# Delta rule stage of a hybrid block: one straight program with changed engine orders, the weight split in two parts, and two products formed on GpSimd

**Trace summary.** One profiled execution on the slowest core, in us unless ns is written; L12 is line 12 of the kernel. 1 busy time (PEld: TensorE's weight loads), 2 busy tenths in 40 slices (PEclk: granted clock), 3 DMA queues, 4 the chain that ended last, 5 costly groups with the idle time before them and its releaser, 6 DMA issues. The chain is left out here.

```text
span 5107.6 us, 115745 instructions
## 1 busy us (share of the span) xinstructions
PE 4345.9 (85%) x46054; PEld 3512.6 (69%) x46054; DVE 3308.5 (65%) x6041; ACT 1936.2 (38%) x4093; POOL 1883.2 (37%) x2065
## 2 busy tenths in 40 slices
PE   4788888888888888888888888689998688699998
PEld 4677677677677677677677677577787344477777
DVE  3777777777777777777777778454555455354454
ACT  2444444444444444444444444222222233122222
POOL 1343444344354343444434434233332211133332
PEclk8888898888888888888888889699999789599999
DMA  1000000000000000000000000000000000000000
GB/s 37 4 10 8 4 10 8 4 10 8 4 10 8 4 10 8 4 10 8 4 10 2 10 2 2 30 17 26 26 15 17 1 1 1 30 27 16 27 15 17
DMA packets 20856, 59.67 MB, mean 12 GB/s; under 512 B 4176, under 2 KB 11216, under 8 KB 18128
## 3 DMA queue, kind: packets, MB, share of 16 engines
q1 hardware_dynamic: 20304, 52.09, 3.0%
HBM read 49.98 MB, written 2.10 MB: 10 GB/s over the span
## 5 line engine op out<-in xcount | busy, mean ns | idle before, releaser
L812 DVE SCALAR_TENSOR_TENSOR d_cv<-d_raw,d_tabk,d_cv 128x512 f32<-128x512 f32 x768 | 689.6, 898 | 85.8 <-ACT d_cv L720 67.7
L995 POOL TENSOR_TENSOR d_bh<-d_gm,cf 128x512 f16<-128x512 f32 x128 | 194.5, 1519 | 1117.2 <-DVE d_gm L861 1117.2
L1520 POOL TENSOR_TENSOR f_eil<-f_ea,f_eih 128x512 fp32r<-128x512 f32 x256 | 330.1, 1291 | 711.0 <-ACT f_eih L1489 711.0
L1580 DVE SCALAR_TENSOR_TENSOR f_ea<-f_eth,f_bank 128x512 f32<-128x512 f32 x256 | 176.2, 688 | 468.8 <-ACT f_eth L1503 468.8
L1503 ACT ACTIVATE f_eth<-f_bank 128x512 f32<-128x512 f32 x256 | 153.0, 598 | 794.5 <-PE f_bank L222 794.5
L222 PE MATMUL f_bank<-f_xh,f_guh 128*128 128x512 f32 x1024 | 415.4, 406 | 33.5 <-PEq L112 19.9
L222 PE MATMUL f_bank<-f_xl,f_guh 128*128 128x512 f32 x1024 | 407.0, 397 | 0.0
L222 PE MATMUL f_bank<-f_xh,f_gul 128*128 128x512 f32 x1024 | 403.9, 394 | 0.0
L222 PE MATMUL a_bank<-a_xh,a_wh 128*128 128x512 f32 x512 | 234.2, 457 | 140.6 <-issue 116.2
L1535 PE MATMUL f_bank<-f_dph,f_eih 128*128 128x256 f32 x1024 | 331.6, 324 | 13.7 <-POOL f_eil L1520 13.7
L710 ACT ACTIVATE d_raw<-a_bank 128x512 f32<-128x512 f32 x256 | 151.8, 593 | 425.0 <-PE a_bank L222 423.9
(11 more groups left out here) (305 smaller groups left out, 12321.3 us busy)
## 6 DMA issues: line engine op xcount, KB each, us to landing
f_gur<-in_gu SPq DMA_DIRECT2D x16, 1024.0 KB, 4.9
a_wr<-in_w SPq DMA_DIRECT2D x16, 768.0 KB, 4.2
f_dpr<-in_dp SPq DMA_DIRECT2D x16, 512.0 KB, 5.7
a_wor<-in_wout SPq DMA_DIRECT2D x16, 256.0 KB, 4.0
x<-in_x SPq DMA_DIRECT2D x1, 2048.0 KB, 8.4
f_sel<-in_sel SPq DMA_DIRECT2D x16, 128.0 KB, 2.1
out_x<-x SPq DMA_DIRECT2D x1, 2048.0 KB, 7.5
b_wr<-in_wqk SPq DMA_DIRECT2D x1, 1024.0 KB, 4.8
```

Source lines behind the costliest of these rows:

```text
L812: m = nc.vector.scalar_tensor_tensor(y, raw[:, blk, :, j:j + P], tap(s.par, blk, j), y, ALU.mult, ALU.add)
L995: nc.gpsimd.tensor_tensor(bh[:, hs(h), :], bn[:, hs(h), :], tile_of(core.ident, HU), ALU.add).then_inc(M["bh_ready"].handle, 1)
L1520: nc.gpsimd.tensor_tensor(il[:, g, :], a3[:, m % 2, :], ih[:, g, :].bitcast(F32), ALU.subtract).then_inc(M["il"].handle, 1)
L1580: nc.vector.scalar_tensor_tensor(a1[:, m % 2, :], th[:, m % 2, :], 1.0, bank[m % 2][:, :], ALU.add, ALU.mult).then_inc(M["a1"].handle, 1)
```

**Timings so far.**

| what | before |
| --- | --- |
| median of 3 runs | 5111.76 us (5110.31 to 5112.7) |
| profiled execution's own time, and its span | 5109.28 us, 5107.6 us |
| busy over the span: TensorE, VectorE, ScalarE, GpSimd | 85%, 65%, 38%, 37% |
| mean busy of 49 us in eight stretches from 953 to 1345 us: TensorE, VectorE, ScalarE, GpSimd | 42.05, 36.72, 22.41, 20.87 us |
| granted TensorE clock, whole span | 0.885 of full speed |
| convolution taps on VectorE (L812), 768 of 128x512 | 898 ns each |
| `bh` on GpSimd (L995), 128 of 128x512 | 1519 ns each, 1117.2 us idle before them |
| bytes by the two instruction queues, and instructions | 6.13 and 1.46 MB, 115745 |

**Computes.**

```python
qkvz = (hidden_states @ W_qkvz).reshape(Bb, Ss, NUM_K, 2 * DK + 2 * RATIO * DV)   # q, k, v, z of 16 key heads
...
mixed = jax.nn.silu(conv(mixed))            # depthwise convolution over time, 4 taps
q = _l2norm(q) * DK ** (-0.5); k = _l2norm(k)
g = -jnp.exp(A_log) * jax.nn.softplus(a + dt_bias); beta = jax.nn.sigmoid(b)

def step(state, inp):
    qt, kt, vt, gt, bt = inp
    state = state * jnp.exp(gt)[..., None, None]
    pred = jnp.einsum('bhk,bhkv->bhv', kt, state)
    delta = (vt - pred) * bt[..., None]
    state = state + kt[..., None] * delta[..., None, :]
    out = jnp.einsum('bhk,bhkv->bhv', qt, state)
    return (state, out)
...
core = core * jax.lax.rsqrt(var + EPS) * norm_weight * jax.nn.silu(z)
return core.reshape(Bb, Ss, VAL_DIM) @ W_out
```

**Change tried.** The hardware loop and its blocks become one block with all steps written out, and semaphores are counted through instead of cleared between bodies. `clear` takes ranges of semaphores, here and in the other stages. The split of a head's weight is done in two parts (q, k, v columns; z columns), at places in the engine orders. GpSimd multiplies decay by beta (`EB`) ahead of `B`, and output by gate (`oz`) ahead of `ga`; VectorE then needs one wide operation per half for `B` and for `ga` instead of four narrow ones. The orders of the engines are written anew. Cut to its core (waits take the counted step instead of per-block numbers everywhere):

```diff
@@ -107,8 +107,13 @@
 
 def clear(nc, sems):
 
-    for s in sems:
-        nc.gpsimd.sem_clear(s)
+    nums = sorted(set(s.num for s in sems))
+    while nums:
+        n = 1
+        while n < len(nums) and nums[n] == nums[0] + n:
+            n += 1
+        nc.gpsimd.sem_clear(range(nums[0], nums[0] + n))
+        nums = nums[n:]
     nc.all_engine_barrier()
 
...
+    part = lambda half: slice(4 * P, WCOLS) if half else slice(0, 4 * P)
+
+    def split_hi(act, half):
+        nc.scalar.activation(wh[:, :, part(half)], wr[:, :, part(half)], ACT.Copy).then_inc(M["w_hi"].handle, 1)
+
+    def split_lo(pool, h, half):
+        M["w_hi"].wait(pool, h, half + 1)
+        nc.gpsimd.tensor_tensor(wl[:, :, part(half)], wr[:, :, part(half)], wh[:, :, part(half)].bitcast(F32), ALU.subtract
+                                ).then_inc(M["w_lo"].handle, 1)
+
     digit = lambda name, letter: name[0] == letter and name[1:].isdigit()
 
...
@@ -498,6 +513,8 @@
             m.then_inc(M["pm_mm"].handle, 1)
         elif name in ("z0", "z1"):
             h = int(name[1])
+            M["w_hi"].wait(pe, s.head, 2)
+            M["w_lo"].wait(pe, s.head, 2)
             bank_free(pe, s, name)
             for j in range(HB):
                 b = HB * h + j
...
@@ -781,6 +798,13 @@
                 M["u_mm"].wait(act, s.k, N_AT + h + 1)
                 M["dl_mm"].wait(act, s.chain, h + 1)
                 nc.scalar.activation(u1[:, s.two, hs(h), :], b3(ybank[h]), ACT.Copy).then_inc(M["u_next"].handle, 1)
+        elif name in ("W0", "W1"):
+            half = int(name[1])
+            h = s.head if half else s.head + 1
+            if s.c == (0 if half else CHUNKS - 1) and 0 < h < NUM_K:
+                act.wait_ge(w_loaded, 16 * (h + 1))
+                M["pm_mm"].wait(act, s.k - half, USE["z1" if half else "v1"] + 1)
+                split_hi(act, half)
         elif name == "osq":
             for h in halves:
...
             y = cv[:, blk % 2, :, :]
             own = M["conv_own"]
-            for j in range(1, TAPS):
+            for j in (halves if len(halves) == 1 else range(1, TAPS)):
                 if j > 1:
                     own.wait(dve, s.k, (TAPS - 2) * blk + j - 1)
...
@@ -854,13 +878,10 @@
         elif name == "B":
             for h in halves:
                 M["kqm_ready"].wait(dve, s.k, h + 1)
-                M["et_ready"].wait(dve, s.k, h + 1)
-                M["bl_ready"].wait(dve, s.k - 1, h + 1)
-                M["fact_ready"].wait(dve, s.fact)
-                for u in range(HU * h, HU * h + HU):
-                    m = nc.vector.scalar_tensor_tensor(bn[:, u, :], kqm[:, u // 2, 0, :], fact(s.par, s.c, NBETA, u, u + 1),
-                                                       et[:, u, :], ALU.mult, ALU.mult)
-                m.then_inc(M["bn_ready"].handle, 1)
+                M["eb_ready"].wait(dve, s.k, h + 1)
+                mine = bn[:, hs(h), :].rearrange("p (b v) n -> p b v n", v=RATIO)
+                nc.vector.tensor_tensor(mine, mine, kqm[:, hb(h), 0, :].unsqueeze(2).broadcast_to([P, HB, RATIO, P]), ALU.mult
+                                        ).then_inc(M["bn_ready"].handle, 1)
         elif name == "S":
...
@@ -945,11 +966,9 @@
             for h in halves:
                 M["ro_ready"].wait(dve, s.k, h + 1)
                 M["o_sum"].wait(dve, s.k, h + 1)
-                M["z_ready"].wait(dve, s.project, 2)
-                for u in range(HU * h, HU * h + HU):
-                    m = nc.vector.scalar_tensor_tensor(oo[:, u, :], oo[:, u, :], ro[:, u:u + 1],
-                                                       zg[:, s.ring, u // 2, u % 2 * P:(u % 2 + 1) * P], ALU.mult, ALU.mult)
-                m.then_inc(M["ga_ready"].handle, 1)
+                M["oz_ready"].wait(dve, s.k, h + 1)
+                nc.vector.tensor_tensor(oo[:, hs(h), :], qs[:, hs(h), :], wide(ro[:, hs(h)], HU), ALU.mult
+                                        ).then_inc(M["ga_ready"].handle, 1)
         elif name == "out":
             for h in halves:
                 M["out_mm"].wait(dve, s.k, h + 1)
...
                 nc.gpsimd.tensor_tensor(gm[:, hs(h), :], tile_of(core.after, HU),
                                         wide(fact(s.par, s.c, LOGG, HU * h, HU * h + HU), HU), ALU.mult
                                         ).then_inc(M["gm_ready"].handle, 1)
+        elif name == "EB":
+            for h in halves:
+                M["et_ready"].wait(pool, s.k, h + 1)
+                nc.gpsimd.tensor_tensor(gm[:, hs(h), :], et[:, hs(h), :],
+                                        wide(fact(s.par, s.c, NBETA, HU * h, HU * h + HU), HU), ALU.mult
+                                        ).then_inc(M["eb_ready"].handle, 1)
         elif name == "BH":
...
+        elif name in ("W0", "W1"):
+            half = int(name[1])
+            h = s.head if half else s.head + 1
+            if s.c == (0 if half else CHUNKS - 1) and 0 < h < NUM_K:
+                M["pm_mm"].wait(pool, s.k - half, USE["z1" if half else "v1"] + 1)
+                split_lo(pool, h, half)
+        elif name == "oz":
+            for h in halves:
+                M["o_ready"].wait(pool, s.k, h + 1)
+                M["z_ready"].wait(pool, s.k, 2)
+                nc.gpsimd.tensor_tensor(qs[:, hs(h), :], oo[:, hs(h), :],
+                                        zg[:, s.ring, hb(h), :].rearrange("p b (v n) -> p (b v) n", v=RATIO), ALU.mult
+                                        ).then_inc(M["oz_ready"].handle, 1)
         elif name == "ro":
             for h in halves:
                 M["o_sum"].wait(pool, s.k, h + 1)
...
     ORDER = {engine: [item.split() for item in order.replace("\n", " ").split("|")] for engine, order in dict(
-        tensor="""c ks|p q|c qs.0|i D|i KK|p k|p v0|p v1|c qs.1|c dl.0|i E|c dl.1|i P0|c o.0|i T0|c o.1|i P1|
+        tensor="""c ks.0|p q|i D.0|c ks.1|i D.1|c qs.0|i KK|p k|p v0|p v1|c qs.1|i E|c dl|i P0|c o.0|i T0|c o.1|i P1|
             p sum|i T1|c s.0|i P2|c s.1|i T2|p z0|i P3|p kt|i T3|c gt.0|i P4|c gt.1|i T4|c out.0|i P5|i TR0|
-            c out.1|i T5|p z1|p kc|i TR1|i F|p vt0|p vt1|i N""",
-        vector="""c ks|c qs.0|p qc|i KK|i B|p kc_|c qs.1|p qg|c dl.0|i S|p kg|c dl.1|i V0|i P0|c o.0|c o.1|i V1|i P1|
-            p v0c|p sum|i V2|i P2|c s|i V3|i P3|c ga|i V4|i P4|p v0g|p v1c|i P5|p z0|p kt|p v1g|p z1|i F|c out""",
-        scalar="""p q|p q0|i D|p k|p k0|p qt|p kt_|p sqq|p v0|p v00|p sqk|i T0|c osq.0|i T1|p v1|c osq.1|i T2|
-            p v10|i T3|p v0t|c gt|i T4|p z0|p v1t|i TR0|i T5|p z1|i TR1|p kc|p vt0|p vt1|i N""",
-        gpsimd="""p q|i D0|p k|i BH.0|p v0|i BH.1|i BL.0|c ss|c d2.0|i BL.1|c d2.1|i PT.0|c ro.0|p v1|c ro.1|i PT.1|
-            p sum""").items()}
-
-    def slots(engine, stage, runs, extra, order):
-        for slot, run in enumerate(runs):
-            extra(engine, slot)
+            c out.1|i T5|p z1|i TR1|i F|p kc|i N.0|p vt0|i N.1|p vt1""",
+        vector="""c ks.0|p qc.1|p qc.2|c ks.1|i KK.0|c qs.0|i KK.1|p qc.3|i B|p kc_.1|p kc_.2|c qs.1|i S|i V0|p kc_.3|
+            p qg|c dl|i P0|p kg|i V1|c o.0|i P1|p v0c.1|p v0c.2|c o.1|i V2|p v0c.3|i P2|c s.0|p sum|c s.1|
+            c ga.0|i V3|i P3|c ga.1|i V4|i P4|p v0g|p v1c|i P5|p z0|c out.0|p kt|p v1g|c out.1|i F.0|p z1|i F.1""",
+        scalar="""p q|p q0|p W1|i D|p k|p k0|p qt|p kt_|p sqq|p v0|p v00|i T0|p sqk|p v1|c osq.0|i T1|c osq.1|i T2|
+            p W0|p v10|i T3|p v0t|c gt.0|i T4|c gt.1|p z0|i TR0|p v1t|i T5|p z1|i TR1|p kc|p vt0|i N.0|p vt1|
+            i N.1""",
+        gpsimd="""i D0|p q|p k|p W1|p v0|c ss.0|i EB|p v1|i BH|c ss.1|c d2|i BL.0|c oz.0|c ro.0|c oz.1|i BL.1|c ro.1|
+            p W0|i PT|p sum""").items()}
+
+    def slots(engine, stage, extra, order):
+        for t in range(STEPS + 2):
+            extra(engine, t)
+            run = {strand: Step(t - back) for strand, back in (("p", 0), ("i", 1), ("c", 2)) if 0 <= t - back < STEPS}
             for strand, name in order:
                 if strand in run:
-                    name, _, half = name.partition(".")
...
+    def head_at(t, back):
+
+        h, off = divmod(t + back, CHUNKS)
+        return h if off == 0 and 0 <= h < NUM_K else -1
+
+    with nc.Block() as block:
+        @block.sync
+        def _(sp):
+            sp.dma_start(wr[:, :, :], w_in[0, :, :, :]).then_inc(w_loaded, 16)
+            sp.dma_start(nwt[:, :], nw_in).then_inc(nw_loaded, 16)
+            sp.dma_start(wor[:, :, :], wout_in[0, :, :, :]).then_inc(wo_loaded, 16)
+            for h in range(1, NUM_K):
+                M["w_hi"].wait(sp, h - 1)
+                M["w_lo"].wait(sp, h - 1)
+                sp.dma_start(wr[:, :, :], w_in[h, :, :, :]).then_inc(w_loaded, 16)
+                M["wo_ready"].wait(sp, h - 1)
+                sp.dma_start(wor[:, :, :], wout_in[h, :, :, :]).then_inc(wo_loaded, 16)
+            sp.wait_ge(nw_loaded, 16)
+            sp.wait_ge(wo_loaded, 16 * NUM_K)
+            sp.wait_ge(w_loaded, 16 * NUM_K)
+
+        @block.scalar
```

(177 more changed lines are left out.)

3 lines of the change are left out of this document (removed).

**Predicted.** No engine is full in the delta rule stage; TensorE's work plus its waits for the others sets a step's length. Savings of 80 + 45 + 110 + 10 = 245 us gave 4867 us, between 4765 and 4985.

**Outcome.** The kernel now needs 7.6% less time.

The changed kernel takes 4724.01 us (median of 4 runs, 4717.43 to 4725.78) against 5111.03 us; the ratio is 0.9243, with a 95% interval of 0.9227 to 0.9259. The profiled execution's span is 4715.7 us against 5107.6 us: 391.9 us less.

The account below looks back on a forecast made before the run.

Parts of the forecast that it names:

- the loop's boundaries: Delta rule stage: each of eight boundaries between loop bodies costs 10.2 us and all go, 80 us saved.
- the barriers elsewhere: Barriers outside the delta rule stage: clearing semaphores by ranges gives some 10 us.
- the split: Step holding a head's weight split: about 3 us longer than neighbours, some 15 heads, 45 us saved when halves are hidden.
- the shorter step: Each of 64 delta rule steps: VectorE sheds 2.7 us in `B` and `ga`, net 1.7 us with new orders, 110 us.
- the prediction's own rule: Delta rule stage: the net time saved a step, put at 1.7 us, counts in 64 steps, giving 110 us.
- The way to be slower that it named: `EB` and `oz`, 6 us together, lie open, returning only 2.7 us: 211 us against 135 saved, 5188 us; slower chance 0.04.

**Why the prediction had the direction right and the size wrong.**

The prediction was 4867 us, between 4765 and 4985; measured are 4724 us, outside the range. It summed four terms: the loop's boundaries (80 us), the barriers elsewhere (10 us), the split (45 us) and the shorter step (110 us). The main cause of the shorter time is the last: the two products on GpSimd, with the wide VectorE operations that they allow, and the new orders of the engines took 277 of the 387 us. The rest came from the written-out loop and the cheaper clearing of semaphores, 111 us.

- **Boundaries and barriers: 90 us forecast, 111 us measured.** With only the loop written out and the semaphores cleared by ranges, the kernel took 5001 us. Inside the 64 steps 68 us went, 12 us at the start, together the forecast 80 us. Behind the stage, where only the clearing of semaphores differs, it was 31 us and not 10 us: that term was mis-sized. Writing the steps out cost nothing in fetched code, as forecast: the instruction queues moved 6.86 MB after against 7.59 MB before.
- **The split: 45 us forecast, nothing measured.** The forecast took the 3 us by which the step with the split is longer than its neighbours, for about 15 heads, and held that a hidden split makes it as short as they are. With the split alone added, 5000.98 us against 5000.63 us; a head's four steps stayed at 191.2 us, as the step with the split got 2.3 us shorter and the two around it 2.1 and 1.3 us longer. TensorE's idle time fell by 30 us, its matmuls took 36 us longer at a lower granted clock. By luck this miss and the one on the barriers nearly cancel: 135 us forecast for all but the step, 111 us measured.
- **The step: 110 us forecast, 277 us measured** (5001 to 4724 us with the two products on GpSimd, the wide operations and the new orders added). This is the term that failed. The prediction reckoned in VectorE's time: 2.7 us a step shed in `B` and `ga`, and a net of 1.7 us a step behind taps slowed by GpSimd. VectorE did shed 2.7 us a step, but that the sum fits is in part luck: the wide operations of `ga` took 1.11 us each instead of 0.68, from 3.0 us a step instead of 2.18. Its taps gave back 2.0 us. By the prediction's own rule the net of 0.7 us would have given 45 us. The mistake was to take VectorE's net time as the price of the step. What made the step shorter is less idle time of TensorE and less time at half clock behind it, as the next point shows. The products and wide operations alone gave 158 us, the new orders with the old narrow operations 191 us.
- **The granted clock was left out of the sum.** Between the kernel with loop and split changed and the final one, TensorE's idle time fell by 121 us and the same 46054 matmuls took 167 us less, at 0.928 instead of 0.886 of full clock. The clock has two levels here, 0.50 and 1.00 of 2.4 GHz, and it fell after TensorE had stood idle. With the products in place and only GpSimd's order changed, the idle time was the same within 6 us, the clock 0.872 instead of 0.908, and the kernel took 4998 us instead of 4843 us; of the 166 us between the two profiled executions 161 us are the matmuls' busy time. With the second half of `qs` taken one convolution tap earlier on VectorE, a wait of 2.3 us in each step fell to 0.8 us at most, one of up to 2.2 us came in its place, the idle time stayed within 7 us, and the kernel was 68 us slower; of the 64 us between the profiled executions 58 us are in the matmuls. A check on the size: 0.872 against 0.908 means 1279 against 889 us at half clock if only the two levels occur, (1 - clock) x 2 x span; matmuls at half speed lose half of that, at most 195 us of the difference. Worked out so for all ten kernels that were run, the time at half clock goes from 679 us, with 4190 us of matmuls, to 1279 us, with 4416 us; a straight line through the ten pairs rises by 0.35 us of busy time for each us at half clock and misses none by more than 18 us. This line is an estimate.
- **The way to be slower that it named**, the product ahead of `B` and the one ahead of `ga` both lying open on the path, did not come about: TensorE's wait for `ga` fell from 90.5 to 36.2 us in 2100 us with the products and the old orders, and to 14.6 us in the end. TensorE's wait for `bh`, which the first product could have lengthened, did grow to 88.9 us, but through the new orders: with the products and the old orders it is 28.5 us against 23.4 without them, and with the new orders and no products 108.2 us.

The Trainium skill, "TensorE: Matmul & The Clock Gate", section "HAM oscillation — how this bites in real kernels", says that waits between bursts of matmuls send the clock back to its lower level again and again, and advises to restructure so that the engine stays fed. The traces agree on the falls, 4 to 12 in each 200 us of the delta rule stage from 200 to 2600 us in every kernel here. The change lowers the time at half clock from 1175 to 679 us and does not end it. The Trainium skill's "GPSIMD Engine Reference", section "1. Specifications", says that GpSimd's way into SBUF is shared with VectorE operations that have two SBUF inputs; the traces agree: the taps took 898 ns before and 1062 ns after, on the mean, and at most 0.75 us where no GpSimd operation ran beside them, while VectorE's additions with one PSUM input stayed near 0.68 us.

Still open is why one arrangement of equal idle time keeps the clock low longer than another. The runs show that it does, and the idle time just in front does not explain it: in one step with the products and GpSimd's new order alone, waits of 2.8 us together had 13.6 us at half clock behind them, and in the same step with its old order waits of 4.3 us had 10.2 us. TensorE's busy time rests on modelled ends, so a part of what is put down to the clock may be waiting inside a group of matmuls. That was not separated. Nor was ScalarE's new order run by itself, or a loop that is kept while semaphores are cleared by ranges.

**What to carry to other kernels.**

Where several engines share a step and none is full, do not price a change by the time that it takes off one engine: list TensorE's waits, and ask which of them goes and which other one comes in its place. Count a wait for more than its length where the granted clock falls behind it, as it did here, and compare TensorE's busy time of the same matmuls between two traces as well as its idle time. Treat the orders of the engines as one set: with the products on GpSimd in place, the three partial sets of new orders that were run were 58 to 274 us slower than the whole set, and two of them slower than the old orders.

**What the runs showed of the hardware that was not expected.**

- The same 46054 matmuls were busy from 4190 to 4416 us, in ten kernels that differ in the loop, in two products and in the engines' orders; the granted clock's mean went from 0.928 to 0.872.
- The kernel with the weight split in two had 30 us less idle time of TensorE and was no faster, and one in which a 2.3 us wait per step gave way to another was 1.4% slower.
- A convolution tap of VectorE took 0.71 to 0.75 us wherever no GpSimd operation ran beside it, and up to 1.8 us beside one; its mean went from 898 to 1262 ns with the amount and the place of GpSimd's work.
- The barriers that are left got cheaper when semaphores were cleared by ranges: 31 us behind the stage in this program, 29 us of it idle time of TensorE.
